# Writing minus the maximum into the score banks by ScalarE and VectorE in place of a ones-row product

### What is the reference?

```python
def _L1_xcond_ref(x, latents, shift, scale, ln1_w, ln1_b, ln2_w, ln2_b, Wq, Wkv, Wo):
    DIM_HEAD = 64; HEADS = 16
    x = layer_norm(x, ln1_w, ln1_b)
    lat = layer_norm(latents, ln2_w, ln2_b)
    lat = lat * (1.0 + scale[:, None, :]) + shift[:, None, :]
    q = jnp.einsum('bld,ed->ble', lat, Wq)
    kv = jnp.einsum('bld,ed->ble', jnp.concatenate((x, lat), axis=-2), Wkv)
    k, v = jnp.split(kv, 2, axis=-1)
    q, k, v = (to_heads(q), to_heads(k), to_heads(v))
    logits = jnp.einsum('bhqd,bhkd->bhqk', q * attn_scale, k * attn_scale)
    w = jax.nn.softmax(logits.astype(jnp.float32), axis=-1)
    out = jnp.einsum('bhqk,bhkd->bhqd', w, v)
    return jnp.einsum('ble,de->bld', out.transpose(0, 2, 1, 3).reshape(b, n2, INNER), Wo)
```

### What was edited?

After the transposed negated maxima of a half-pass are in `q_shift`, a new entry "spread" of TensorE multiplies the ones row with them once, into a whole bank pair, and ScalarE copies that into `seed` (128x2x512). For the first two units of each step after the first, an engine copies `seed` into the unit's bank pair ahead of its products: ScalarE for the first unit, VectorE for the second. These units then leave out the ones-row product and add to what lies in the banks. The copies stand last in their engine's order of the step before. A unit is treated so only if a whole product has been written to its bank pair before and nothing that covers it in part since (`seeded_scores`); the other units stay as they were. Products that share a bank now start only once, and three small tiles are allocated elsewhere.

```diff
-def turns_of(place):
-
-    lanes = [[(head, m) for m in range(4)] for head in range(2)]
+def turns_of(place, first):
+
+    lanes = [[(head, m) for m in range(first, 4)] for head in range(2)]
...
             if s == 0:
-                order += produce
+                order += produce + [("spread", h)]
...
             if s == CHUNKS + 2 and h:
                 order.append(("output", h - 1))
+            if s < LAST:
+                order += [("seed", h, i) for i in tiles_of(s + 1)[0:2]]
...
+def seeded_scores(order, entries):
+
+    asked = {e[1:3] for e in order if e[0] == "seed"}
+    whole = [False, False]
+    out = {}
+    for n, e in enumerate(entries):
+        if e[0] == "scores":
+            if e[1:3] in asked and whole[n % 2]:
+                out[e[1:3]] = 1 + sum(i % 2 == e[2] % 2 for _, i in out)
+            elif e[2] < TILES:
+                whole[n % 2] = True
+        elif e[0] == "shift" or e[0] == "produce" and LAST in (e[2], e[4]):
+            whole[n % 2] = False
+    return out
...
                 def scores(e, h, i, f):
-                    wait_free(e)
+                    with_seed = (h, i) in seeded
+                    if with_seed:
+                        wait(pe, ("seeded_scalar", "seeded_vector")[i % 2], seeded[h, i])
+                    else:
+                        wait_free(e)
...
-                        return pe.matmul(slot(e)[0:n, head, :], left, right, start=m == 0, stop=m == 3)
-
-                    turns = [(head, m) for m in range(4) for head in range(2)]
+                        return pe.matmul(slot(e)[0:n, head, :], left, right, start=m == 0, stop=m == 3,
+                                         skip_group_check=with_seed)
+
+                    first = 1 if with_seed else 0
+                    turns = [(head, m) for m in range(first, 4) for head in range(2)]
                     if f is not None:
-                        turns = turns_of(PLACES[i % 4])
+                        turns = turns_of(PLACES[i % 4], first)
...
+                def spread(e, h):
+                    wait_free(e)
+                    for head in range(2):
+                        last = pe.matmul(slot(e)[:, head, :], one_rows[heads[head], :], q_shift[heads[head], :], start=True,
+                                         stop=True)
+                    last.then_inc(S["made"].sem, 1)
...
+                    elif e[0] == "spread":
+                        wait_made(act, e)
+                        act.activation(seed[:], slot(e), ACT.Copy).then_inc(S["spread"].sem, 1)
+                    elif e[0] == "seed":
+                        if e[1:] in seeded and e[2] % 2 == 0:
+                            entry = scores_entry[e[1:]]
+                            wait_read(act, entry)
+                            wait(act, "spread", e[1] + 1)
+                            act.activation(slot(entry), seed[:], ACT.Copy).then_inc(S["seeded_scalar"].sem, 1)
...
+                    elif e[0] == "seed":
+                        if e[1:] in seeded and e[2] % 2:
+                            entry = scores_entry[e[1:]]
+                            wait_read(v, entry)
+                            wait(v, "spread", e[1] + 1)
+                            v.tensor_copy(slot(entry), seed[:]).then_inc(S["seeded_vector"].sem, 1)
```

More of the change, by code:

```diff
@@ L1781, in perceiver_attention @@
         "cleared", "weights_even", "weights_odd", "wo_even", "wo_odd", "made", "expd", "high", "low", "valued", "qhigh", "qlow", "shifted", "filled", "peaked",
-        "largest", "raw_keys", "first_low", "z_high", "z_low", "wk_high", "wk_low", "negated", "added", "summed", "pooled", "denominated", "inverted", "evacuated", "scaled", "joined")}
+        "largest", "raw_keys", "first_low", "z_high", "z_low", "wk_high", "wk_low", "negated", "spread", "seeded_scalar", "seeded_vector", "added", "summed", "pooled", "denominated", "inverted", "evacuated", "scaled", "joined")}
     order = perceiver_order()
-    ringed = ("queries", "produce", "scores", "shift", "denominators", "output")
+    ringed = ("queries", "produce", "scores", "shift", "spread", "denominators", "output")
     entries = [e for e in order if e[0] in ringed]
@@ L1787, in perceiver_attention @@
     number = {}
-    for kind in ("queries", "scores", "shift", "denominators", "output", "add", "peak", "evacuate", "invert", "scale", "sum",
+    for kind in ("queries", "scores", "shift", "spread", "denominators", "output", "add", "peak", "evacuate", "invert", "scale", "sum",
                  "pool", "split", "split_weights"):
@@ L1797, in perceiver_attention @@
     scored = {e[1:3]: number[e] for e in entries if e[0] == "scores"}
+    scores_entry = {e[1:3]: e for e in entries if e[0] == "scores"}
+    seeded = seeded_scores(order, entries)
     fills = []
@@ L1813, in perceiver_attention @@
         q_shift = k.sb("pair_q_shift", [P, HALF], F32R, ctx=ctx)
+        seed = k.sb("pair_seed", [P, 2, HALF], ctx=ctx)
         z_high = k.sb("pair_z_high", [P, 2, BLOCK], F32R, ctx=ctx)
@@ L1877, in two_steps_back, with wait_read @@
             return (h, s - 2) if s >= 2 else (h - 1, s - 2 + BLOCKS)
+        def wait_read(engine, e):
+            n = place[e] - 2
+            if n < 0:
+                return
+            old = entries[n]
+            if old[0] == "queries":
+                wait(engine, "qlow", number[old])
+            elif old[0] == "produce":
+                if old in first_keys:
+                    wait(engine, "raw_keys", first_keys[old])
+                elif old in highs:
+                    wait(engine, "low", highs[old] - len(first_keys))
+                if old in made_values:
+                    wait(engine, "valued", made_values[old])
+            elif old[0] == "scores":
+                wait(engine, "expd", number[old])
+            elif old[0] == "shift":
+                wait(engine, "shifted", number[old])
+            elif old[0] == "spread":
+                wait(engine, "spread", number[old])
+            elif old[0] == "denominators":
+                wait(engine, "denominated", number[old])
+            elif old[0] == "output":
+                wait(engine, "joined", number[old])
         with nc.Block() as block:
@@ L1892, in wait_free @@
                 def wait_free(e):
[L1893 to L1913, removed]
+                    wait_read(pe, e)
                 def queries(e, h):
@@ L1938, in produce @@
                             last = pe.matmul(slot(e)[0:n, 1, t * P:(t + 1) * P], k.zT[:, a:a + n], wv[:, vg % 2, :],
-                                             start=True, stop=True)
+                                             start=t == 0, stop=True, skip_group_check=t > 0)
                     last.then_inc(S["made"].sem, 1)
@@ L2037, in _ @@
                         shift(e, *e[1:])
+                    elif e[0] == "spread":
+                        spread(e, *e[1:])
                     elif e[0] == "denominators":
@@ L2262, in build @@
         k.stat = k.sb("row_statistics", [P, 3, CT + 1])
-        k.bn = k.sb("row_bn_stats", [P, CT + 1, 6])
-        k.moments = k.sb("row_moments", [P, CT + 1, 2])
-        k.shift = k.sb("row_shift", [P, CT + 1])
         k.x = k.sb("x_rows", [P, TT, D])
@@ L2271, in build @@
         with ExitStack() as first:
+            k.bn = k.sb("row_bn_stats", [P, CT + 1, 6], ctx=first)
+            k.moments = k.sb("row_moments", [P, CT + 1, 2], ctx=first)
+            k.shift = k.sb("row_shift", [P, CT + 1], ctx=first)
             k.rows = k.sb("row_parameters", [P, len(ROWS), D], ctx=first)
@@ L2276, in build @@
                 causal_layer(k, A)
+        k.bn = k.sb("tile_bn_stats", [P, TT, 6])
+        k.moments = k.sb("tile_moments", [P, TT, 2])
         if 3 in stages:
```

### What did one profiled run look like?

How to read it: one execution, slowest core, us unless ns; L and a number is a source line. 1 busy time by engine, 2 the same in 40 slices (tenths; PEclk the granted TensorE clock), 3 DMA queues, 4 the chain that set the end, 5 groups by cost and what they waited for, 6 DMA issues and landing times. The chain is left out here.

```text
span 3467.6 us, 51309 instructions
## 1 busy us (share of the span) xinstructions
PE 3161.2 (91%) x18553; PEld 1869.9 (54%) x18553; DVE 2477.6 (71%) x4344; ACT 1753.5 (51%) x2179; POOL 2020.0 (58%) x1288
## 2 busy tenths in 40 slices
PE   5979798487459999999999999999999999999998
PEld 3757677233425555555555555555655555555445
DVE  6979898753268777877777777787777778768533
ACT  5758576244224455455455445545545554554442
POOL 3857566111234666666666666666666667666770
PEclk8989899567679999999999999999999999999998
DMA  1000000000400000000000000000000000000001
GB/s 63 1 1 1 1 1 1 12 1 1 145 20 3 1 1 1 4 1 1 4 1 1 1 4 1 1 4 1 1 4 1 1 1 2 1 1 1 1 1 36
DMA packets 20602, 28.49 MB, mean 8 GB/s; under 512 B 5124, under 2 KB 12424, under 8 KB 20232
## 3 DMA queue, kind: packets, MB, share of 16 engines
q1 hardware_dynamic: 19016, 22.09, 1.9%
q0 software_dynamic: 1344, 3.15, 0.3%
HBM read 21.56 MB, written 3.67 MB: 7 GB/s over the span
## 5 line engine op out<-in xcount | busy, mean ns | idle before, releaser
L2065 ACT ACTIVATE pair_probs<-banks 128x1024 f32<-128x1024 f32 (+1 forms) x944 | 966.3, 1027 | 979.5 <-PE banks L1973 927.5
L2128 DVE TENSOR_REDUCE pair_peaks<-banks 128x1 f32<-128x512 f32 (+1 forms) x1800 | 1085.4, 665 | 262.3 <-PE banks L1954 248.3
L2226 POOL TENSOR_TENSOR pair_total_pool<-pair_total_pool,pair_probs 128x1536 f32<-128x1536 f32 x208 | 725.3, 3487 | 627.6 <-DVE pair_total L2142 622.4
L1996 PE MATMUL banks<-pair_probs,pair_values 128*64 128x512 f32 (+1 forms) x3776 | 872.4, 600 | 0.0
L1954 PE MATMUL banks<-pair_k_high,pair_q_high 64*128 64x512 f32 (+1 forms) x1920 | 568.1, 442 | 19.7 <-DVE pair_peaks L2121 10.1
L2215 POOL TENSOR_TENSOR pair_total_pool<-pair_total_pool,pair_probs 128x1024 f32<-128x1024 f32 x224 | 536.8, 2396 | 38.8 <-POOL pair_total_pool L2226 21.3
L2142 DVE TENSOR_TENSOR pair_total<-pair_total,pair_probs 128x512 f32<-128x512 f32 (+2 forms) x464 | 461.2, 994 | 97.5 <-ACT pair_probs L2065 70.1
L1996 PEld LDWEIGHTS banks<-pair_probs,pair_values 128*64 128x64 f32 (+1 forms) x3776 | 248.4, 136 | 469.2 <-issue 381.6
L1973 PE MATMUL banks<-pair_q_shift,pair_one_rows 64*128 64x512 f32 (+1 forms) x1888 | 475.5, 396 | 3.1 <-ACT pair_probs L2065 3.1
L1954 PEld LDWEIGHTS banks<-pair_k_high,pair_q_high 64*128 64x128 f32 x1920 | 262.2, 184 | 350.2 <-issue 202.5
L1973 PE MATMUL banks<-pair_q_high,pair_k_high 64*128 64x512 f32 (+1 forms) x1888 | 426.5, 390 | 0.0
(11 more groups left out here) (335 smaller groups left out, 4051.6 us busy)
## 6 DMA issues: line engine op xcount, KB each, us to landing
expert_w<-in_fc SPq DMA_DIRECT2D x32, 256.0 KB, 3.6
context_rows<-in_ctx SPq DMA_DIRECT2D x10, 320.0 KB, 6.1
dense_w<-in_We SPq DMA_DIRECT2D x2, 1024.0 KB, 9.1
experts_in<-expert_zeros SPq DMA_DIRECT2D x1, 1024.0 KB, 3.8
expert_b<-in_fc_b SPq DMA_DIRECT2D x2, 512.0 KB, 5.0
expert_rows<-experts_in SPq DMA_DIRECT2D x16, 64.0 KB, 1.9
experts_out<-expert_result POOLq DMA_DIRECT2D x4, 256.0 KB, 4.4
row_parameters<-in_rows SPq DMA_DIRECT2D x1, 896.0 KB, 8.0
```

The source lines that it names most:

```text
L1996: last = pe.matmul(out[heads[head], :], values[0:n, ring_of(h // 2, i // 4), i % 4, heads[head]], probs_of(h, i)[0:n, head, :], start=i == ...
L2065: act.activation(probs_of(h, i)[0:n], slot(e)[0:n], ACT.Exp, scale=1.0 / 8.0).then_inc(S["expd"].sem, 1)
L2128: v.reduce_max(peaks[:, head, t, b:b + 1], fill_bank(f, head)[:, 0:width(b)], axis=AX).then_inc(S["peaked"].sem, 1)
L2226: pool.tensor_tensor(pooled[:], pooled[:], three, ALU.add).then_inc(S["pooled"].sem, 1)
```

### How fast was the old version?

| | |
|---|---|
| time, median of 3 runs | 3472.3 us (3472.14 to 3477.58) |
| span of the profiled execution | 3467.6 us |
| PE busy | 3161.2 us, 91% |
| DVE busy | 2477.6 us, 71% |
| ACT busy | 1753.5 us, 51% |
| POOL busy | 2020.0 us, 58% |

### What was expected?

The prediction took TensorE to issue without a real pause in attention, with VectorE's copy delaying the maxima. It summed 3472.3 + 46 - 15 + 10 = 3513 us, range 3420 to 3545.

### Did it help?

New time over old: 1.0279, so slower.

| | before | after |
|---|---|---|
| median | 3472.2 us | 3569.1 us (3567.9 to 3576.0) |
| ratio to before | | 1.0279, interval 1.0264 to 1.0294 |
| span of the profiled execution | 3467.6 us | 3567.6 us |
| PE, DVE, ACT busy | 91%, 71%, 51% | 89%, 76%, 55% |

The account below looks back on a forecast made before the run.

Parts of the forecast that it names:

- +46 us for odd half-passes: Half-passes that also make keys: VectorE's copy delays the maxima, 6.6 us in each of 7 half-passes, +46 us.
- -15 for the others: Half-passes without keys: half-pass 0 gives 4.8 us, seven more 1.0 each, the last about 3; -15 us.
- +10 for the starts of the half-passes: Start of 16 half-passes: spreading product and its evacuation keep a bank pair from the denominators, 0.6 us each, +10 us.
- ScalarE's copy falls into idle time: Copy into the first unit's bank pair: claimed to fall into ScalarE's idle time; no cost was added for it.
- +0.2 us a step, +1.14 with a reciprocal: Key-making half-passes: 1.22 us of copy against 0.8 us left; +0.2 us in ten steps, +1.14 in four.
- 0.34 us a step: Half-passes without keys: gain per step from two dropped pairs, counted as 0.34 us instead of 0.46 because exponentials hold TensorE.
- The price of a pair: Ones-row products in attention: 423.0 us for 1664, taken as about 0.23 us a pair, one per head.
- The steps with a reciprocal were to lose 0.6 us: Four steps in each of seven half-passes without keys: VectorE's work of 9.25 us exceeds the 8.66 us step, costing 0.6.

### Why the direction was right and the size wrong

The kernel became 97 us slower (3472.2 to 3569.1), where 3513 with a range to 3545 was forecast. The main cause is what stands ahead of and behind the new copies in the orders of ScalarE and VectorE: a copy that TensorE needs stands behind an instruction that waits for TensorE, or ahead of maxima that TensorE needs. The engines' busy time, 55% and 76% of the span, doesn't show it. The largest part is the first step of the half-passes, +48 us; with ScalarE's copy of that step moved ahead of the evacuation of the output, and all work kept, the kernel took 3529.3 us. The other large part is VectorE's copy, in the odd half-passes (those that also make keys and values) and in the step that makes the output: without VectorE's copies it took 3500.8 us. With neither VectorE's copies nor those of the first step it took 3463.7, faster than before.

The forecast added up +46 us for odd half-passes, -15 for the others and +10 for the starts of the half-passes. Measured were +38, -7 and +48, and +18 for the step that makes the output, which had no term.

- **The start of a half-pass was the step that failed.** The forecast took 0.6 us for each of 16, +10 us, because the spreading product (the one that makes the seed) keeps a bank pair from the denominators. With no copies in the first step what is left of this was 0.5 to 0.6 us, so the size was right, by luck: the wait was not the reason. In odd half-passes the denominators' product waited 0.74 us for VectorE to read the keys, but before it had waited 0.87 us at the same place, for GpSimd's sum. In even ones it didn't wait at all, and the 0.5 us are the time from the spreading product's start to the denominators' (1684.46 to 1684.96). What was not looked at is what lies ahead of ScalarE's copy in ScalarE's order. There lies the evacuation of the output, which waits for TensorE's last product of that step; so the copy couldn't begin before TensorE had run out of work, and TensorE waited 0.60 + 1.02 us. The premise "ScalarE's copy falls into idle time" was true of its load, since 2.12 us of idle time stood just before, and false of its place. The first step went from 11.54 to 14.65 us in odd and from 9.99 to 13.41 in even half-passes. Half-pass 0 has no output to evacuate. There TensorE waits 2.91 us (0.60 before) while the spreading product, its evacuation and the copy follow one another, and the step grew by 3.0 us.

- **The wait costs more than its length.** After it the granted clock was 0.52 for 3 us, and a pair of products started every 0.43 us instead of 0.23. Thirteen of the 15 first steps with the wait of 1.62 us had this drop. In the two that kept a granted clock of 1.00 the step took 13.69 us instead of 14.64 in an odd half-pass and 12.03 instead of 13.46 in an even one. So the drop costs about 0.95 us in odd and 1.4 us in even half-passes, by an estimate from these steps some 15 of the 48 us. Why two steps were spared stays open. The Trainium skill, page "TensorE: Matmul & The Clock Gate", section "Wait — 56ns, not 53.3ns?", has products of 512 columns start every 426.7 ns at 1.2 GHz and every 215.7 ns at 2.4. This trace is near both, with 430 and 230 ns between the starts of two pairs.

- **Odd half-passes were sized nearly rightly.** The forecast was that 1.22 us of copy ahead of the maxima don't fit in 0.8 us, and fit still less behind a reciprocal: +0.2 us a step, +1.14 with a reciprocal. Measured were +1.04 in the four with a reciprocal, and +0.20 in only six or seven of the other ten, since the last steps of a half-pass hardly changed or became shorter and the one with the output is told apart: together 38 us where 46 were forecast. The mechanism stands too: with the copy put ahead of the sums, its bank pair was ready early, and these steps still took 11.59 and 10.79 us, TensorE now waiting 51.6 us in all for the maxima.

- **The step that makes the output was not in the sum.** It lost 1.3 us in each of 14 half-passes, 18 us. The second unit's bank pair there is that of the output product, so VectorE waits for this product, joins it in 0.69 us and copies for 1.23 us, while TensorE has only one unit to do. Without VectorE's copies this step took 11.64 and 9.82 us, against 11.64 and 9.75 before. The forecast had looked at what holds the bank pair for the denominators only.

- **Even half-passes gained less, and lost less, than forecast.** 0.34 us a step was forecast, 0.10 measured (8.65 to 8.55). The price of a pair, 0.23 us, was right but not what it was read from: 423.0 us for 1664 products make 0.51 us a pair, since each product is shown with a length (392 ns) that overlaps the next one's, while the starts of two pairs lie 0.23 us apart (1725.16 and 1725.39). Such a pair is gone from each of two units, but the third unit waits for the exponential of the first, and that exponential can begin only 0.23 us earlier: the third unit starts 0.22 us sooner and not 0.46. What the second unit gained was next to nothing: without VectorE's copies, and with that unit's product back, even steps took 8.57. Why the 0.22 shrinks to 0.10 by the end of the step was read from the timeline only: the products of the two heads start staggered after the third unit, which the second fill's wait for a bank of the maxima would explain; no run isolates it. The steps with a reciprocal were to lose 0.6 us and lost 0.03. The forecast added the lengths of VectorE's instructions to 9.25 us, but neighbours overlap by about 0.1 us: a copy of 1.21 us began at 1851.73 and the next instruction at 1852.85, so that the same work fits in 8.68, with 0.10 us of it idle.

The Trainium skill, page "Perfetto Trace Analysis", section "Tensor Engine Instruction (MATMUL, LD_WEIGHTS)", calls ScalarE, VectorE and GpSimd strict first-in-first-out. The traces agree: ScalarE's copy, which had nothing left to wait for, began only behind the evacuation (1826.80, then 1827.29), and moving it ahead gave 40 us.

### What carries over to other kernels?

Before work is given to an engine with idle time, look at what stands ahead of it in that engine's order and what that waits for, once for each kind of step, the rare ones too: here 30 first and output steps cost 66 of 97 us. An engine whose results free buffers for the busy one has as little room as the time until those buffers are wanted, whatever its share. And where a busy engine's units wait for the result of the unit two before, a shorter unit is worth at most what it brings forward in that chain: here one unit a step gave 0.07 to 0.08 us of 0.23, and a second one at most 0.02.

### What did the runs show of the hardware?

- After a wait of 1.62 us, in a stage where TensorE was busy 2027.8 of 2100 us, the granted clock fell to the lower level for about 3 us in 13 of 15 first steps. That cost 0.95 to 1.4 us more. In the kernel without VectorE's copies five of 15 such waits had no drop.
- Copies of 128x1024 float32 from the tile `seed` into the score banks took 1.03 us on ScalarE and 1.22 on VectorE, as much as VectorE's copy that stays out of the banks (1.22).
- TensorE added its products to contents that ScalarE or VectorE had written into a bank pair, with no loss in pace: pairs started every 0.23 us in such units too.
